# Early second readings, a fourth tap block in every strip, paired stores, and lower pixels in the mixing banks

**Profiler page.** How to read it: one execution, slowest core, us unless ns; L and a number is a source line. 1 busy time by engine, 2 the same in 40 slices (tenths; PEclk the granted TensorE clock), 3 DMA queues, 4 the chain that set the end, 5 groups by cost and what they waited for, 6 DMA issues and landing times.

```text
span 930.8 us, 18524 instructions; the slowest of 8 cores (927.4 to 930.8 us)
## 1 busy us (share of the span) xinstructions
PE 894.1 (96%) x6831; PEld 529.9 (57%) x6831; DVE 822.7 (88%) x760; ACT 700.2 (75%) x1027; POOL 718.4 (77%) x376
## 2 busy tenths in 40 slices
PE   1989999999999999999999999999999999999997
PEld 0346655655655655655566566656666666666641
DVE  0664999999998999999999999999998989898997
ACT  4746788788778788878778777887778777777761
POOL 0001588889888889889889988998889888888875
PEclk9999999999999999999999999999999999999998
DMA  9918678777878877767888998877788888888764
GB/s 196 218 27 186 131 165 187 173 173 157 177 166 186 179 164 174 170 149 179 189 201 193 202 201 196 190 171 183 173 198 189 199 191 203 192 194 200 179 153 105
DMA packets 130397, 164.29 MB, mean 177 GB/s; under 512 B 18740, under 2 KB 101252, under 8 KB 130308
## 3 DMA queue, kind: packets, MB, share of 16 engines
q1 hardware_dynamic: 130020, 162.99, 78.8%
q10 hardware_dynamic: 288, 0.13, 0.0%
HBM read 25.96 MB, written 16.78 MB: 46 GB/s over the span
## 4 chain that ended last, share of the span: by engine, by line
PE 84%; DVE 5%; SPq 4%; DMA 3%; ACT 2%; issue 2%; POOL 1%; DVEq 0%; ACTq 0%; POOLq 0%
PE fresh L857 26%; PE sums L872 21%; PE mixed_h L844 13%; PE side L904 6%; PE side L829 6%; PE side L811 3%; DVE sums L1080 3%; PE side L823 3%; PE side L803 3%; DMA band<-plane 2%; PE sums L803 1%; SPq L392 1%; PE sums L811 1%; SPq L362 1%; SPq L360 1%
## 5 line engine op out<-in xcount | busy, mean ns | idle before, releaser
L1080 DVE SCALAR_TENSOR_TENSOR sums<-plane,w_dw_sb,sums 128x1024 f32<-128x1024 f32 (+1 forms) x506 | 594.1, 1210 | 51.6 <-ACT sums L641 44.8
L463 POOL TENSOR_TENSOR filtered<-copied_h,gains 128x1024 f32<-128x1024 f32 x121 | 287.1, 2373 | 34.7 <-ACT copied_h L603 31.0
L857 PEld LDWEIGHTS fresh<-sq,filtered 128*128 128x128 f32 x2032 | 245.8, 191 | 96.6 <-ACT plane L614 49.9
L857 PE MATMUL fresh<-sq,filtered 128*128 128x128 f32 x2032 | 292.3, 287 | 1.0 <-ACT plane L614 1.0
L872 PE MATMUL sums<-band,diagonals 96*32 96x512 f32 (+2 forms) x2064 | 228.3, 582 | 2.6 <-DMA band<-plane 2.2
L614 ACT COPY plane<-fresh 128x512 f32<-128x512 f32 x254 | 149.5, 589 | 43.6 <-PE fresh L857 39.2
L479 POOL TENSOR_TENSOR gate<-second,gate 128x1024 f32<-128x1024 f32 x63 | 149.1, 2367 | 9.3 <-ACT gate L661 0.8
L483 POOL TENSOR_TENSOR X<-projected,X 128x512 f32<-128x512 f32 x62 | 79.7, 1286 | 97.0 <-ACT projected L673 97.0
L470 POOL TENSOR_TENSOR second<-product,second 128x1024 f32<-128x1024 f32 x63 | 150.5, 2390 | 2.9 <-DVE second L1080 2.9
L844 PE MATMUL mixed_h<-w_in_sb,spectra 64*128 64x256 f32 x1024 | 145.2, 402 | 2.0 <-ACT spectra L597 1.1
L603 ACT COPY copied_h<-mixed_h 128x1024 f32<-128x1024 f32 x121 | 121.5, 1004 | 31.8 <-PE mixed_h L844 31.7
(11 more groups left out here) (100 smaller groups left out, 711.2 us busy)
## 6 DMA issues: line engine op xcount, KB each, us to landing
band<-plane SPq DMA_DIRECT2D x756, 130.0 KB, 2.5
band<-plane SPq DMA_DIRECT2D x136, 129.8 KB, 2.4
X<-in_x SPq DMA_DIRECT2D x64, 256.0 KB, 5.4
result<-X SPq DMA_DIRECT2D x126, 128.0 KB, 2.5
stat_x<-in_x SPq DMA_DIRECT2D x32, 256.0 KB, 5.9
X<-plane SPq DMA_DIRECT2D x12, 130.0 KB, 2.5
filtered<-in_w SPq DMA_DIRECT2D x1, 288.0 KB, 6.3
sq<-in_square SPq DMA_DIRECT2D x2, 64.0 KB, 6.7
```

The costliest lines, as they stand in the source:

```text
L463: nc.gpsimd.tensor_tensor(filtered[:, u % UNITS, :, :], copied_h[:, u % 2, :, :], gains[:, :].unsqueeze(1).broadcast_to([128, 4, 2 * HID]) ...
L857: last = nc.tensor.matmul(bank[:, r, :], filtered[:, u % UNITS, 2 * (r % 2) + r // 2, HID * c:HID * c + HID], to_pixels, start=True, stop= ...
L1080: nc.vector.scalar_tensor_tensor(out=goes, in0=window(n, c, tap, row, rows), scalar=w_dw_sb[:, c, tap:tap + 1], in1=there, op0=ALU.mult, o ...
```

**Starting point.**

| what | before |
| --- | --- |
| median of 3 runs (lowest, highest) | 933.26 us (932.45, 934.74) |
| time of the profiled execution | 932.6 us |
| its span on the slowest core (all cores) | 930.8 us (927.4 to 930.8) |
| TensorE matmul busy | 894.1 us, 96% |
| VectorE busy | 822.7 us, 88% |
| ScalarE busy | 700.2 us, 75% |
| GpSimd busy | 718.4 us, 77% |
| DMA, mean of the span | 164.29 MB, 177 GB/s |
| chain that ended last, by engine | PE 84%, DVE 5%, SPq 4%, DMA 3%, ACT 2% |
| same chain, TensorE's largest lines | fresh 26%, sums 21%, mixed_h 13% |

**Task.**

```python
def _L0_conv_ref(x, weight):
    bx = _ste_binarize(x)
    bw = _ste_binarize(weight)
    return lax.conv_general_dilated(bx, bw, window_strides=(1, 1), padding=[(1, 1), (1, 1)], ...)

def _L1_conv_ref(x, w_in, w_dw, fft_params, w_out):
    ps = 8
    h = jnp.einsum('oc,bchw->bohw', w_in, x)
    B, C, H, W = h.shape
    hp = h.reshape(B, C, H // ps, W // ps, ps, ps)
    hf = jnp.fft.rfft2(hp) * fft_params
    h = jnp.fft.irfft2(hf, s=(ps, ps)).reshape(B, C, H, W)
    h = jax.lax.conv_general_dilated(h, w_dw, window_strides=(1, 1), padding='SAME', ..., feature_group_count=C)
    x1, x2 = jnp.split(h, 2, axis=1)
    g = jax.nn.gelu(x1, approximate=False) * x2
    return jnp.einsum('oc,bchw->bohw', w_out, g)

x = x + _L0_conv_ref(_gn(x), L0_conv_weight)
x = x + _L1_conv_ref(_gn(x), L1_conv_w_in, L1_conv_w_dw, L1_conv_fft_params, L1_conv_w_out)
```

**Modification.** The fourth copy and tap block are used in all strips before the last four, so the shared order holds for strips 0 to 41. The second readings of groups 16 to 25 fall in front of slot 3 (`SLOTS_STATS` and three in front of the loop), eight of them into the still unused `band`. The sign convolution goes through `fresh` with a semaphore of its own, the lower four rows of pixels through the two banks of `mixed_h`. Stores are made for two strips at a time, and stand with the loads between the lower and the upper copies. The order of some instructions changes on ScalarE, TensorE and GpSimd. Not shown: the names of the new semaphores and the last slots.

```diff
-STAT_LEAD, SIGN_LEAD, CONV_LEAD, STEP_LEAD = 36, 21, 19, 1
+SIGN_LEAD, CONV_LEAD, STEP_LEAD = 22, 19, 1
+PAIRED_STORES = N - 8
+EARLY_STATS = (X_RING + 2, X_RING + 10)
+SLOTS_STATS = {0: (19, 20, 21), 1: (22, 23), 2: (24, 25), 3: (26,), 5: (27,), 9: (28,), 13: (29,), 17: (30,), 21: (31,)}
-FOURTH = N - STAT_LEAD - 2
-ORDER = "BBBBBABABA"
-FOURTH_ORDER = "BBBBABBBA"
+ORDER = "BBBBABBBA"
 SHARED_ORDER = "BBBBaBaBaBAA"
 def fourth_copy(n):
-    return FOURTH <= n < TAIL
+    return n < TAIL
...
+        mixed_bank = [mixed_h[:, p].rearrange("p a b -> p (a b)").rearrange("p (r w) -> p r w", w=W) for p in range(2)]
+        def pixel_bank(n, q, c):
+            if q and FIRST_FRAMES <= n + 1 < LAST and (c == 0 or "conv" in side_work(n + 1)):
+                return mixed_bank[c]
+            return fresh[:, :, :]
+        def stat_room(g):
+            if not early_stats(g):
+                return stat_x[:, g % STAT_RING]
+            slot, k = divmod(g - EARLY_STATS[0], 4)
+            return band[:, slot].rearrange("p g r w -> p (g r w)")[:, CHUNK * k:CHUNK * k + CHUNK].rearrange("p (r w) -> p r w", w=W)
...
 # SyncE
                 elif n >= BAND_RING:
                     sp.wait_ge(started, n - BAND_RING + 1)
+                else:
+                    sp.wait_ge(summed, EARLY_STATS[0] + 4 * n + 4)
                 copy_rows(n, 0)
                 copy_rows(n, 1)
...
             for t in range(N):
                 if real(t - 2):
                     lower_rows(t - 2)
+                if 6 <= t < PAIRED_STORES + 5:
+                    if t % 2 == 0:
+                        store_group((t - 6) // 2)
+                elif PAIRED_STORES + 5 <= t < LAST:
+                    store(t - 5)
+                if t % 2 and X_RING <= (t + 25) // 2 < GROUPS:
+                    load((t + 25) // 2)
+                for g in side_work(t - 1)["stats"]:
+                    if EARLY_STATS[1] <= g < GROUPS - STAT_RING:
+                        load_stat(g + STAT_RING)
                 if real(t - 1):
                     upper_rows(t - 1)
-                if real(t - 4):
-                    store(t - 4)
-                if t % 2 == 0 and X_RING <= (t + 26) // 2 < GROUPS:
-                    load((t + 26) // 2)
-                for g in work.get("stats", ()):
-                    if g + STAT_RING < GROUPS:
-                        load_stat(g + STAT_RING)
...
 # GpSimd
                 if t >= FIRST_FRAMES:
                     frame(t, 0)
+                    frame(t, 1)
+                if "conv" in work:
+                    conv_part(work["conv"])
                 if real(t - 4):
                     residual(t - 4)
-                if t >= FIRST_FRAMES:
-                    frame(t, 1)
-                if "conv" in work:
-                    conv_part(work["conv"], t)
...
 # ScalarE
+                if real(t - 5):
+                    keep_projection(t - 5)
                 if real(t - 4):
                     gelu(t - 4)
...
                 if real(t - 1):
                     keep_pixels(t - 1, 1, 0)
-                if real(t - 4):
-                    keep_projection(t - 4)
+                if "sign" in work:
+                    sign_part(work["sign"])
+                for g in work["stats"][-1:]:
+                    stat_part(g)
                 if real(t - 1):
                     keep_pixels(t - 1, 1, 1)
+                if "conv" in work:
+                    keep_conv(work["conv"])
...
-                if "conv" in work:
-                    keep_conv(work["conv"], t)
-                for g in work.get("stats", ()):
-                    stat_part(g)
-                if "sign" in work:
-                    sign_part(work["sign"])
...
 # TensorE
             def mix(n, q):
+                if q == 0 and FIRST_FRAMES <= n - 1:
+                    pe.wait_ge(kept, 4 * (n - 2) + (4 if "conv" in side_work(n - 1) else 3))
...
             def pixels(n, q, c, bank=None):
+                if bank is None:
+                    bank = pixel_bank(n, q, c)
+                if q and FIRST_FRAMES <= n + 1 < LAST:
+                    pe.wait_ge(copied, 2 * (n + 1 - FIRST_FRAMES) + 2)
+                    if c and "conv" not in side_work(n + 1):
+                        pe.wait_ge(kept, 4 * n + 2)
+                elif q + c == 0 and FIRST_FRAMES <= n < LAST and "conv" in side_work(n):
+                    pe.wait_ge(conv_kept, n + CONV_LEAD - FIRST_CONVS + 1)
+                else:
+                    pe.wait_ge(kept, 4 * n + 2 * q + c - (1 if n == LAST and q + c else 0))
...
+                if "step" in work:
+                    spectrum(USES[t, "D"])
                 if t == 0:
                     first_conv(CONV_LEAD)
-                if "step" in work:
-                    spectrum(USES[t, "D"])
                 if real(t - 1):
                     pixels(t - 1, 1, 0)
                 if 0 < t < FIRST_FRAMES:
                     first_conv(CONV_LEAD + t)
-                if real(t - 4):
-                    project(t - 4)
                 if real(t - 1):
                     pixels(t - 1, 1, 1)
                 if "conv" in work:
-                    side_bank(USES[t, "C"])
-                    conv(side[:, :], work["conv"]).then_inc(side_full, 1)
+                    pe.wait_ge(kept, 4 * (t - 1) + 2)
+                    conv(fresh[:, :, :].rearrange("p r w -> p (r w)"), work["conv"]).then_inc(conv_full, 1)
+                if real(t - 4):
+                    project(t - 4)
```

More of the change, by code:

```diff
@@ L33 @@
 UNITS = 3
-STAT_LEAD, SIGN_LEAD, CONV_LEAD, STEP_LEAD = 36, 21, 19, 1
+SIGN_LEAD, CONV_LEAD, STEP_LEAD = 22, 19, 1
 FIRST_FRAMES = 3
+PAIRED_STORES = N - 8
 FIRST_CONVS = CONV_LEAD + FIRST_FRAMES
-FIRST_STATS = STAT_LEAD // 2
+EARLY_STATS = (X_RING + 2, X_RING + 10)
+SLOTS_STATS = {0: (19, 20, 21), 1: (22, 23), 2: (24, 25), 3: (26,), 5: (27,), 9: (28,), 13: (29,), 17: (30,), 21: (31,)}
 FIRST_SIGNS = (SIGN_LEAD + 1) // 2
@@ L77, in vector_ops @@
 def vector_ops(n):
-    fourth = fourth_copy(n)
-    taps = {"A": iter([tap for tap in A_TAPS if not fourth or tap != FOURTH_TAP]), "B": iter(range(SEED_TAP + 1, ADDED_TAP)),
+    taps = {"A": iter([tap for tap in A_TAPS if tap != FOURTH_TAP]), "B": iter(range(SEED_TAP + 1, ADDED_TAP)),
             "a": iter(SHARED_TAPS)}
     rows = {"A": (0, PS), "B": (0, PS), "a": (SHARED_ROW, PS - SHARED_ROW)}
-    order = SHARED_ORDER if shared(n) else FOURTH_ORDER if fourth else ORDER
+    order = SHARED_ORDER if shared(n) else ORDER
     return [(int(which == "B"), next(taps[which]), *rows[which]) for which in order]
@@ L113, in taps_done, with early_stats @@
     return max([i + 1 for i, op in enumerate(OPS) if op[:2] == (n, c) and row in (None, op[3])] or [0])
+def early_stats(g):
+    return EARLY_STATS[0] <= g < EARLY_STATS[1]
 def real(n):
@@ L124, in side_work @@
         out["step"] = t + STEP_LEAD
[L125 to L131, removed]
+    out["stats"] = SLOTS_STATS.get(t, ())
+    if t % 2 == 0 and 0 <= t < N - SIGN_LEAD:
         out["sign"] = (t + SIGN_LEAD) // 2
@@ L156, in bank_uses @@
         for name, there in (("M", "mean" in work), ("S0", "spread_mean" in work), ("S1", "spread" in work),
-                            ("T", "step" in work), ("D", "step" in work), ("P", t >= 4), ("C", "conv" in work)):
+                            ("T", "step" in work), ("D", "step" in work), ("P", t >= 4)):
             if there:
@@ L192, in preact_layers @@
         product = sb("product", [128, PS, W])
-        from_side = sb("from_side", [128, BANK])
+        from_fresh = sb("from_fresh", [128, BANK])
         projected = sb("projected", [128, BANK])
@@ L261, in preact_layers @@
         stat_in = [sem(f"stat_in{k}") for k in range(STAT_RING)]
+        early_in = [sem(f"early_in{k}") for k in range(EARLY_STATS[1] - EARLY_STATS[0])]
         band_in = [sem(f"band_in{k}") for k in range(BAND_RING)]
@@ L268, in preact_layers @@
         side_free = sem("side_free")
+        conv_full = sem("conv_full")
+        conv_kept = sem("conv_kept")
         x1_done = sem("x1_done")
@@ L348, in load_stat @@
             def load_stat(g):
-                if g >= X_RING + STAT_RING:
+                if EARLY_STATS[1] <= g < EARLY_STATS[1] + STAT_RING:
+                    sp.wait_ge(summed, g - EARLY_STATS[1] + X_RING + 1)
+                elif g >= EARLY_STATS[1]:
                     sp.wait_ge(summed, g - STAT_RING + 1)
+                landed = early_in[g - EARLY_STATS[0]] if early_stats(g) else stat_in[g % STAT_RING]
                 for p in range(2):
-                    sp.dma_start(stat_x[64 * p:64 * p + 64, g % STAT_RING], rows_in(x, p, 2 * g, 2)).then_inc(stat_in[g % STAT_RING], 16)
+                    sp.dma_start(stat_room(g)[64 * p:64 * p + 64], rows_in(x, p, 2 * g, 2)).then_inc(landed, 16)
             def copy_rows(n, dy):
@@ L375, in upper_rows @@
                     for room in range(5):
-                        sp.wait_ge(stored[room], 128)
+                        sp.wait_ge(stored[room], 64)
```

(81 more changed lines are left out.)

**After the run.** The edit saved 3.2% of the run time.

The changed kernel takes 903.9 us against 933.9 us, a ratio of 0.968 with a 95% interval of 0.966 to 0.971: 30 us faster, more than three times the 9 us that were forecast.

What follows compares the result with a forecast made beforehand. TensorE was taken to bound the kernel where the change acts. The sum was 933.3 - 10.5 (fourth block, shared order) + 2 (start) - 0.5 (lower pixels) = 924.3 us, range 915 to 935.

Steps and rivals of the forecast that it cites:

- The fourth block with the shared order: Strips 0 to 25: removes a tap from VectorE and halves a TensorE block; 0.4 us a strip, about -10.5 us.
- the term of -0.5 us "in all": Lower pixels in the mixing banks: removes the plane-copy wait, 13.8 us in 17 slots, mostly covered by matmuls; -0.5 us.
- nine tenths: Profile page of the kernel before: TensorE busy in nine tenths or more of every slice after the first.
- the danger: Stores and loads before the upper copies, sixteen copies a slot: taps wait for the band, 0.6 us in 26 slots.
- that rival: Taps' band wait eats the gain in 26 slots; 2 us start, 4 us later slots: 939 us; chance of slower 0.14.
- The start: Before slot 3 and in strip 0: six more second readings, sixteen copies instead of twelve; +2 us.

**Why the prediction was too small.**

**What was right.** TensorE sets the pace, and only work or restarts taken from it shorten a slot. The fourth block with the shared order was forecast at 0.4 us in each of the first 26 strips. Taken out of the changed kernel alone, it lengthened their undisturbed slots from 13.00 to 13.42 us. The mechanism and its size in a slot were right.

**The step that failed** is the term of -0.5 us "in all" for the lower pixels in the mixing banks, with the reason that the matmuls in front cover the wait for the plane copy and that the mixing now waits for the same copies. It came to some 17 us: on the slowest core the strips became 24.2 us shorter, 7.4 us of it by the fourth block (on the mean of the eight cores 26.8 and 8.9 us). Every undisturbed slot became 0.31 us shorter, also where the taps' blocks are the same before and after: 13.31 to 13.00 us with a sign convolution, 12.31 to 12.00 without. This is the main cause of the outcome: without the fourth block of the early strips, which is worth 7 to 8 us, the change still gained 22 of its 30 us, some 16 of them in the strips. Two experiments split the 0.31 us, and in a slot their parts add up:

- 0.11 us is the first lower pixel group's wait for ScalarE's copy of the group before. With that group alone back in the single bank, slots took 13.11 and 12.12 us.
- 0.20 us is the place of the projection. With the projection put back between the two lower pixel groups, the banks kept and its copy in time, slots took 13.20 and 12.21 us. The forecast had no term for this move.

In the whole time the two cost 3.8 and 6.7 us, less than 59 such slots (6.5 and 11.8 us); where the rest went was followed for one slot only, that of strip 41, which took 10.77 us with the projection put back and 12.92 us in the change.

The second part has little to do with the wait. A group of eight 128x128 weight loads takes 0.89 us from its first load to the first load of the next 128x128 group, but 1.09 to 1.10 us when the next group has another tile shape, 128x64 or 64x128, even where that group's bank had been free for almost a microsecond. The change leaves one such edge less in a slot; a free mixing bank is what allows the two pixel groups to stand side by side. That a change of the tile shape keeps the next load from running ahead fits the slots read here, but it is argued and not shown: the direct trial, with the projection as full 128x128 tiles, did not settle it, since that projection takes 1.82 us instead of 1.01. The Trainium skill, TensorEngine Tiling (Array Packing), Key Properties, says that changing the tiling mode, not just the tile, drains the engine; the edges of 1.10 against 0.89 us agree with it.

**How the rows misled.** Two readings hid the 0.31 us. TensorE was shown busy for 60.00 of 60 us in seven of eight stretches of the kernel before; the ends of matmuls are modelled. The Trainium skill, Perfetto Trace Analysis, Identifying the Most-Contended Engine, says that matmul busy time is not a good measure of how close one is to the roofline, the best that the engine can do; this trace agrees: 60.00 of 60 us busy, and slots that still became 2.3% shorter. And the one wait that did show, 0.81 us of weight-load idle "for the plane copy" in each slot, was no loss at all. Behind a projection the loads stand idle for 0.81 us whatever follows, also in the changed kernel, where no bank is waited for. The real loss was in steps with no idle time printed beside them, and only the distances between starts showed it. A smaller slip: the page has TensorE at nine tenths in 37 of 40 slices, not in every slice after the first; no term hung on it.

**The copies.** The prediction named the danger that stores and loads in front of the upper copies would make the taps wait. It was the other way round: with the upper copies put back in front of them, and all else as in the change, the kernel took 909.3 us instead of 903.9. The lower copies are the next to be needed, and with stores and loads behind the upper copies, these stand in the way of the next slot's lower ones. (The sum of that rival does not come out either: 0.6 us in each of 26 slots is 15.6 us, which with its 2 and 4 us and the other terms gives 944 us and not 939.)

What the copies allow was a larger matter than the forecast had it. The compute part of the change alone, with copies, stores and readings in about the order of before, took 931.1 us (ratio 0.998): on its slowest core the shorter slots were given back, as the taps waited some 4 to 5 us for copies in 180 to 200 us, and about as long for VectorE's taps, and strip 0 came later than before. The new order of issues brought that to 919.8 us; about half of this lies in front of strip 0, where two readings no longer stood between its copies, most of the rest in strips 0 to 25, and from strip 26 on it changed little. The early readings and paired stores brought 911.8 us, from strip 26 on by the paired stores, as the readings are over there; the fourth block 903.9 us. So the saving on TensorE is the cause, and copies in time, by their order and by a lighter queue, are what lets it count. The order, the readings and the stores were not tried on the kernel before without the compute part. Its trace leaves them little beyond the start: its strips 0 to 41 lasted 573.3 us, and undisturbed slots alone come to 569.9 us.

**The start and the fourth block's sum.** The start was forecast 2 us longer for six more readings and four more copies, and the first strip came 4.2 us earlier (3.1 us on the mean of the eight cores). In the trace the readings stand mostly where ScalarE had been idle. The spectrum of strip 1 went ahead of a convolution, so its mixing began at 66.3 instead of 67.8 us. The first taps began at 87.2 us without a wait, where before they had waited 1.3 us for copies and began at 90.0; there two loads of a reading had gone out between strip 0's copies. The fourth block's 26 x 0.42 = 10.9 us became 7.4 us in the strips' own time, because the changed kernel lost 5.6 us in those strips to slower slots, against 2.1 us without the block (8.9 us on the mean of the eight cores).

**What to carry to other kernels.**

On an engine whose busy time is modelled, measure a stage by the distance between starts, group by group, and compare each group with its own shortest distance: what lay above it here was a wait or an edge to another tile shape, also where no idle time was printed. Try groups of the same tile shape side by side, and give them the banks to stand there: here that was worth 0.20 us of a 13 us slot. Before shortening the slot of the bounding engine, look at what is only just in time: what is needed next should be issued first, and a queue that is nearly full made lighter.

**What had not been expected of the hardware.**

The two halves of the projection, two 128x64 tiles, take 1.01 us together. Computed as two full 128x128 tiles with half of the weights zero, the same moving data took 1.82 us, and the kernel 973.3 us. The four matmul records of the narrow halves, about 0.6 us each, lie within 1.08 us and so overlap; those of the wide ones, of the same length, take 1.98 us. The wide halves are also added up in one bank; what share that has was not tried.
